# A round's first twelve matmuls go ahead of the wait for the turned maxima, and the projection's second half gets another PSUM bank

## The chip, the core and the metric

The kernel runs on one core of a Trainium2 chip. The metric is the device time of one execution in microseconds; a version's time is the median of several executions. Engines are named as in the profile: PE is the matrix engine (PEld its weight loads), DVE the vector engine, ACT the scalar engine, POOL the GpSimd engine, SP the engine that issues most DMAs. PSUM has eight banks, and each matmul group here fills one of them (128 partitions by 512 floats).

## What is computed

The reference is one gated cross-attention block followed by a mixture-of-experts block, for 8 batches of 512 tokens of width 256. Cut to what matters:

```
x = x + tanh(g_xattn) * attention(layernorm(x), ctx, ctx, mask)   # 16 heads of 16
x = x + tanh(g_ffn)   * moe(layernorm(x))                         # 8 experts, top 2, exact gelu

scores = where(mask == 0, -1e9, q @ k.T / 4);  attn = softmax(scores);  out = attn @ v @ wo.T + bo
probs  = softmax(x @ router_w + router_b);  each token goes to its 2 best experts
out_e  = gelu(x @ up[e].T) @ down[e].T
```

The mask of this input leaves at most 64 keys visible, alike for every query, and the kernel tests that at run time and takes a short path (the functions whose names begin with `few_`). All matrix products are made of three passes with a high and a low part of each operand.

## The kernel before

**Stages.** A start (weights, mask, the first batch's projections), eight rounds for the attention, one for each batch, then the experts. Rounds 0 and 1 are written out, rounds 2 to 6 are a loop in every engine's program, round 7 is written out again (`few_last`). After the rounds the tokens lie sorted by expert in memory, and a long matmul stage works through them. The rounds are a software pipeline: round b finishes the softmax of batch b, makes the output projection and residual of batch b-1 and its second normalisation and routing, ranks and scatters batch b-2, and makes the queries, scores and maxima of batch b+1.

**A round on PE** (`few_body`): scores with keys as rows for batch b into eight banks (`few_shifted(w, 0)` into banks 0 to 3, `few_shifted(w, 1)` into banks 4 to 7), the first half of the output projection (`proj` 0), x of the next batch turned (`turn_x`), the ranks, the second half of the projection (`proj` 1), attention times values (`few_av`), the query projection (`q` 0 and 1), then scores with queries as rows, whose row maxima DVE takes, the denominators, the routing logits, and last the maxima turned (`turn_max`, bank 5). The scores of `few_shifted` are made of twelve matmuls of 32 rows by 512 columns out of keys and queries, and four more that subtract the maximum (`max_w` times `MS`); `MS` is the copy that ACT makes of the turned maxima (`copy_max`, L661). ACT then takes the exponentials bank by bank (L656).

**Order.** Each engine runs its instructions in the order in which they are written. Between engines there are counting semaphores, two for each bank: `full[bank]`, raised when its matmuls have written it, and `free[bank]`, raised when its reader is done. A table gives each item its bank; `take` waits until the item that held the bank before has been read, and `is_read` waits until a given item has been read. So two items in the same bank are tied to each other: `proj` 1 can't begin before DVE has read `proj` 0 (`few_residual`, L1643, which adds the projection to x) if both have the same bank.

**Beside it.** POOL adds the bias to x (L1871) when its DMA has landed, then makes the low part of the attention's output (L1937, twice), which `proj` needs (`ot_ready`). DVE's routing chain (`choose`, L1465 to L1503) and the statistics and Newton steps (`few_stats2`, `newton`) stand between. SP loads the next x when ACT has normalised the last one.

Of the kernel before, what the change touches and what calls it, by code (L numbers as in the profile page):

```python
# [44 lines left out]
def in_turn(items):  # L45
# [14 lines left out]
             (("score", 0, 0), 0), (("score", 0, 1), 1), (("score", 0, 2), 2), (("score", 0, 3), 4),  # L60
             (("score", 1, 0), 6), (("score", 1, 1), 7), (("score", 1, 2), 0), (("score", 1, 3), 1), (("val",), 3), (("max",), 5)]
FEW_ROUND = ([(("st", 0, p), p) for p in range(4)] + [(("st", 1, p), 4 + p) for p in range(4)]
             + [(("proj", 0), 1), (("xt", 0), 0), (("rank",), 2), (("xt", 1), 5), (("proj", 1), 1), (("num", 0), 7), (("den",), 6),
                (("q", 0), 1), (("q", 1), 5), (("num", 1), 2), (("score", 0, 0), 4), (("score", 0, 1), 1), (("den_t",), 6), (("val",), 3),
                (("score", 1, 0), 5), (("score", 1, 1), 0), (("inv", 0), 6), (("score", 0, 2), 4), (("score", 0, 3), 3),
                (("score", 1, 2), 5), (("inv", 1), 1), (("x2t", 0), 4), (("x2t", 1), 7), (("score", 1, 3), 6), (("logits",), 3),
# [42 lines left out]
def xattn_moe(nc, t):  # L109
# [3 lines left out]
    with ExitStack() as ctx:  # L113
# [33 lines left out]
        def sba(name, shape, dt=F32):  # L147
            return sbA.enter_context(nc.sbuf_tensor(name, shape, dt))
# [4 lines left out]
        xt = sba("xt_r", [P, 2, KD, S], F32R)  # L153
# [53 lines left out]
        def sbg(name, shape, dt=F32):  # L207
            return gen.enter_context(nc.sbuf_tensor(name, shape, dt))
# [13 lines left out]
        den = sbg("den", [P, S // 32])  # L222
# [570 lines left out]
        def _(pe):  # L793
            def mm(o, a, b_, start, stop):
                return pe.matmul(o, a, b_, start=start, stop=stop, skip_group_check=True)  # L795
# [28 lines left out]
            def take(w, item, made=(), made_by=None):  # L824

                latest = {}
                for other in made:
                    latest[(made_by or w).bank(other)] = other  # L830
                for bank, other in latest.items():
                    if bank != w.bank(item):
                        pe.wait_ge(free[bank], (made_by or w).before(other) + 1)
                n = w.before(item)
                if not (isinstance(n, int) and n <= 0):
                    pe.wait_ge(free[w.bank(item)], n)
                return ps[:, WORK + w.bank(item), :]

            def give(w, item, ins):
                ins.then_inc(full[w.bank(item)], 1)  # L840
# [8 lines left out]
            def is_read(w, item):  # L849

                pe.wait_ge(free[w.bank(item)], w.before(item) + 1)
# [231 lines left out]

            def few_shifted(w, m):

                if m == 0:
                    is_read(w.prev, ("max",))
                banks = [take(w, ("st", m, p)) for p in range(4)]
                for i, (c, a) in enumerate(((0, 0), (0, 1), (1, 0))):
                    for p in range(4):  # L1090
                        r = slice(32 * p, 32 * p + 32)
                        mm(banks[p], KD4[r, c, m, 2 * p:2 * p + 2, :].rearrange("p h n -> p (h n)"), qb[r, a, m, :], i == 0, False)
                for p in range(4):
                    r = slice(32 * p, 32 * p + 32)
                    give(w, ("st", m, p), mm(banks[p], max_w[r, m, :], MS[r, :], False, True))
# [53 lines left out]
            def few_body(b, w):  # L1149
                def last(item, run, *args):  # L1150
                    run(w, *args) if has(b, -1) else skip(w, [item])

                few_shifted(w, 0)
                few_shifted(w, 1)
                last(("proj", 0), proj, b - 1, 0)
                turn_x(w, b + 1, 0)
                rank(w, b - 2) if has(b, -2) else skip(w, [("rank",)])
                turn_x(w, b + 1, 1)
                last(("proj", 1), proj, b - 1, 1)
                few_av(w, 0)  # L1160
                project(w, ("q", 0))
                project(w, ("q", 1))
                few_av(w, 1)
                few_scores(w, b + 1, 0, 0)
                few_scores(w, b + 1, 0, 1)
                turn_den(w)
                few_values(w)
                few_scores(w, b + 1, 1, 0)
                few_scores(w, b + 1, 1, 1)
                spread(w, b, 0)  # L1170
                few_scores(w, b + 1, 0, 2)
                few_scores(w, b + 1, 0, 3)
                few_scores(w, b + 1, 1, 2)
                spread(w, b, 1)
                turn_x2(w, b - 1) if has(b, -1) else skip(w, [("x2t", 0), ("x2t", 1)])
                few_scores(w, b + 1, 1, 3)
                last(("logits",), logits)
                turn_max(w, [(1, 1), (1, 3)])

            def few_last(w, w_end):  # L1180
                few_shifted(w, 0)
                few_shifted(w, 1)
                projs(w, B - 2)
                few_av(w, 0)
                few_av(w, 1)
                rank(w, B - 3, ("rank", B - 3))
                turn_den(w)
                spread(w, B - 1, 0)
                spread(w, B - 1, 1)
                projs(w_end, B - 1)  # L1190
                turn_x2(w, B - 2, pay_last)
                logits(w)
                rank(w, B - 2)
                turn_x2(w_end, B - 1)
                logits(w_end)
                rank(w_end, B - 1)
# [853 lines left out]
```

## Time and profile before

| what | us |
|---|---|
| median of 3 executions | 738.06 |
| lowest, highest | 736.73, 738.7 |
| the profiled execution, its own time | 735.35 |
| its span in the trace | 733.5 |
| rounds 0 to 7 begin on PE with `few_shifted` (trace) | 41.3 to 232.6 |
| expert stage | about 300 to the end |

The profiled execution took 735.35 us, of which 733.5 us are the span of the trace and 1.85 us lie around it. It was 2.7 us shorter than the median of the three others. In the profile a time is the start of an instruction since the span's start; "idle before" is time in which the engine stood still before it, with what released it.

### The profile page before, as it was taken

Reading aid. Unit: us, or ns where it says so; the run is one execution under the profiler, and the core shown is the slowest. Engines: PE = TensorE matmul, PEld = TensorE weight load, DVE = VectorE, ACT = ScalarE, POOL = GpSimd, SP = SyncE. Lnnn points to the kernel's source line nnn. Section 1 sums busy time; section 2 is a strip of 40 time slices with the busy share of each in tenths; the row PEclk is TensorE's granted clock in tenths of the full one; section 3 lists DMA queues with packets and bytes.
Section 4 is the critical chain, followed back from the end, with each engine's and each line's share of the span. In section 5 each row is a group of like instructions: output and inputs, shape, how many; then the busy total and the mean of one; then the engine's idle time right before and its main releaser. Section 6 shows DMA issues by size and latency. Waiting matters only on the chain.

```text
span 733.5 us, 15429 instructions
## 1 busy us (share of the span) xinstructions
PE 639.5 (87%) x5118; PEld 579.2 (79%) x5119; DVE 407.1 (55%) x1001; ACT 350.9 (48%) x626; POOL 240.4 (33%) x192
## 2 busy tenths in 40 slices
PE   2778998997989640699999999999999999999993
PEld 2546666666667440699999999999999999999993
DVE  5755887888978674345334454345363354333331
ACT  4355555557546340545436464354554454353440
POOL 2401142453455427653313222231322313132231
PEclk9999999999999765799999999999999999999997
DMA  7301323523427216373623535335335223232332
GB/s 243 95 21 36 102 80 96 159 66 105 145 68 258 82 64 215 100 204 53 161 50 44 159 44 162 54 44 155 51 87 117 50 42 49 51 44 46 44 51 22
DMA packets 74651, 68.23 MB, mean 93 GB/s; under 512 B 27648, under 2 KB 69120, under 8 KB 74624
## 3 DMA queue, kind: packets, MB, share of 16 engines
q1 hardware_dynamic: 52176, 33.99, 16.4%
q0 software_dynamic: 14576, 21.36, 15.4%
q10 hardware_dynamic: 7872, 12.58, 5.2%
q8 instruction: 10, 0.16, 0.1%
q14 instruction: 17, 0.14, 0.1%
HBM read 39.87 MB, written 25.02 MB: 88 GB/s over the span
## 4 chain that ended last, share of the span: by engine, by line
PE 70%; DVE 17%; issue 5%; ACT 3%; DMA 2%; POOL 1%; DVEq 1%; POOLq 0%; SPq 0%; ACTq 0%
PE ps L795 65%; PE ps L857 3%; DVE st L1286 2%; PE ps L1255 2%; DVE MX L1611 1%; DVE lg L1470 1%; DVE lg L1483 1%; DMA raw<-in_mask 1%; ACT xn L515 1%; POOL routed L1879 1%; DVE x L1643 1%; DVE lg L1485 1%; DMA routed<-pay,slot_i 1%; DVE nw L1307 1%; DVE nw L1305 1%
## 5 line engine op out<-in xcount | busy, mean ns | idle before, releaser
L795 PE MATMUL ps<-dn_r,hr_r 128*128 128x256 f32 x1728 | 222.4, 280 | 0.0
L795 PE MATMUL ps<-xet_r,up_r 128*128 128x256 f32 x1728 | 212.6, 279 | 3.0 <-DVE xet_r L1792 1.6
L795 PEld LDWEIGHTS ps<-dn_r,hr_r 128*128 128x128 f32 x1728 | 209.5, 188 | 0.0
L1969 POOL DMA_INDIRECT out_rows<-ye,meta x72 | 112.3, 1560 | 296.1 <-DVE ye L1814 275.9
L795 PEld LDWEIGHTS ps<-xet_r,up_r 128*128 128x128 f32 x1728 | 205.1, 189 | 4.8 <-issue 4.8
L1804 DVE TENSOR_TENSOR hr_r<-hf,hr_r 128x512 fp32r<-128x512 f32 x144 | 99.7, 692 | 153.7 <-ACT hf L768 153.7
L767 ACT ACTIVATE hr_r<-ps 128x512 fp32r<-128x512 f32 x144 | 86.6, 601 | 188.6 <-PE ps L795 188.6
L768 ACT ACTIVATE hf<-ps 128x512 f32<-128x512 f32 x144 | 86.1, 598 | 0.0
L1879 POOL DMA_INDIRECT routed<-pay,slot_i x56 | 54.9, 980 | 54.9 <-DVEq L1519 40.0
L1814 DVE TENSOR_SCALAR ye<-ps,meta 128x256 f32<-128x256 f32 x72 | 31.6, 480 | 57.3 <-PE ps L795 52.0
L795 PE MATMUL ps<-KD_r,qb_r 128*128 128x512 f32 x192 | 51.6, 406 | 1.7 <-issue 1.7
L795 PEld LDWEIGHTS ps<-KD_r,qb_r 128*128 128x128 f32 x192 | 33.9, 188 | 14.8 <-issue 7.9
L750 ACT ACTIVATE xet_r<-ps 128x512 fp32r<-128x512 f32 x37 | 22.5, 609 | 47.2 <-PE ps L1210 25.0
L1792 DVE TENSOR_TENSOR xet_r<-ps,xet_r 128x512 fp32r<-128x512 f32 x37 | 25.6, 691 | 33.1 <-ACT xet_r L750 33.1
L1611 DVE TENSOR_REDUCE MX<-ps 128x8 f32<-128x512 f32 x64 | 40.4, 678 | 1.2 <-PE ps L795 1.0
L795 PEld LDWEIGHTS ps<-wo_r,OT_r 128*128 128x128 f32 x192 | 26.4, 210 | 15.5 <-DVE x L1643 6.2
L795 PE MATMUL ps<-wo_r,OT_r 128*128 128x256 f32 x192 | 29.2, 308 | 10.3 <-DVE x L1643 5.0
L1871 POOL TENSOR_TENSOR xres<-xres,gbo_b 128x1024 f32<-128x1024 f32 x7 | 16.5, 2351 | 59.3 <-DMA xres<-in_x 59.0
L656 ACT ACTIVATE prob<-ps 128x512 f32<-128x512 f32 x64 | 32.1, 622 | 4.6 <-PE ps L795 4.6
L1937 POOL TENSOR_TENSOR OT_r<-att,OT_r 128x512 fp32r<-128x512 f32 x14 | 17.7, 1278 | 36.7 <-ACT OT_r L683 36.7
L795 PEld LDWEIGHTS ps<-xt_r,wq_r 128*128 128x128 f32 x96 | 18.8, 203 | 11.5 <-DVE x L1643 4.2
L795 PE MATMUL ps<-xt_r,wq_r 128*128 128x512 f32 x96 | 25.9, 422 | 1.5 <-DVE xt_r L1392 1.5
(177 smaller groups left out, 676.0 us busy)
## 6 DMA issues: line engine op xcount, KB each, us to landing
xe<-routed SPq DMA_DIRECT2D x37, 265.0 KB, 2.7
up_raw<-in_up ACTq DMA_DIRECT2D x6, 1024.0 KB, 6.1
dn_raw<-in_down ACTq DMA_DIRECT2D x6, 1024.0 KB, 8.9
xin<-in_x SPq DMA_DIRECT2D x10, 512.0 KB, 3.5
out_rows<-x SPq DMA_DIRECT2D x8, 512.0 KB, 6.4
xres<-in_x SPq DMA_DIRECT2D x7, 512.0 KB, 5.7
ctv_r<-ct_r SPq DMA_DIRECT2D x16, 128.0 KB
up_raw<-in_up SPq DMA_DIRECT2D x2, 1024.0 KB, 8.6
```

The source lines that it names most:

```text
L656: nc.scalar.activation(prob[:, m, p, :], ps[:, w.bank(item), :], ACT.Exp, scale=SCALE).then_inc(free[w.bank(item)], 1)
L750: nc.scalar.activation(xet[:, 0, :, :], ps[:, 5, :].rearrange("p (k n) -> p k n", k=2), ACT.Copy).then_inc(s["xt_hi"], 1)
L767: nc.scalar.activation(hr[:, 0, p, :], bank, ACT.Gelu)
L768: nc.scalar.activation(hf[:, p, :], bank, ACT.Gelu).then_inc(s["act_f"], 1)
L795: return pe.matmul(o, a, b_, start=start, stop=stop, skip_group_check=True)
L857: ins = pe.transpose(o[:, q * P:(q + 1) * P], src(q), ident[:, :])
L1611: v.tensor_reduce(MX[:, q, :].rearrange("p (g r) -> p g r", r=32)[:, :, 2 * m:2 * m + 2], bank.rearrange("p (g x n) -> p g x n", g=4, x=2) ...
L1792: v.tensor_tensor(xet[:, 1, :, :], ps[:, 5, :].rearrange("p (k n) -> p k n", k=2), xet[:, 0, :, :].bitcast(F32), ALU.subtract).then_inc(s[ ...
L1804: v.tensor_tensor(hr[:, 1, p, :], hf[:, p, :], hr[:, 0, p, :].bitcast(F32), ALU.subtract).then_inc(s["h_lo"], 1)
L1814: ins = v.tensor_scalar(ye[:, half, :], ps[:, 3 + half, 0:D], meta[:, half, bass.ds(e + 1, 1)], None, ALU.mult)
L1879: pool.indirect_dma_start(routed, bass.IndirectOffsetOnAxis(ap=slot_i[:, slots, j, q:q + 1], axis=0), src[:, q, :], None).then_inc(s["scat ...
L1969: pool.indirect_dma_start(out, bass.IndirectOffsetOnAxis(ap=meta[:, half, 0:1].bitcast(I32), axis=0), ye[:, half, :], None, compute_op=ALU ...
```

## The change

Two edits. In the table of a round `proj` 1 stands in bank 3 instead of bank 1. In `few_shifted(w, 0)` the wait until the turned maxima have been read (by ACT's copy into `MS`) moves from ahead of everything to just ahead of the four matmuls that use `MS`. The tables of the start and of round 7 stay; the moved wait is in all eight rounds.

```diff
 FEW_ROUND = ([(("st", 0, p), p) for p in range(4)] + [(("st", 1, p), 4 + p) for p in range(4)]
-             + [(("proj", 0), 1), (("xt", 0), 0), (("rank",), 2), (("xt", 1), 5), (("proj", 1), 1), (("num", 0), 7), (("den",), 6),
+             + [(("proj", 0), 1), (("xt", 0), 0), (("rank",), 2), (("xt", 1), 5), (("proj", 1), 3), (("num", 0), 7), (("den",), 6),
...
             def few_shifted(w, m):
 
-                if m == 0:
-                    is_read(w.prev, ("max",))
                 banks = [take(w, ("st", m, p)) for p in range(4)]
                 for i, (c, a) in enumerate(((0, 0), (0, 1), (1, 0))):
                     for p in range(4):
                         r = slice(32 * p, 32 * p + 32)
                         mm(banks[p], KD4[r, c, m, 2 * p:2 * p + 2, :].rearrange("p h n -> p (h n)"), qb[r, a, m, :], i == 0, False)
+                if m == 0:
+                    is_read(w.prev, ("max",))
                 for p in range(4):
                     r = slice(32 * p, 32 * p + 32)
                     give(w, ("st", m, p), mm(banks[p], max_w[r, m, :], MS[r, :], False, True))
```

PE's program at the top of the loop of rounds 2 to 6, before the change. `work_free5` is the semaphore of the turned maxima's bank, `KD_r` the keys, `qb_r` the queries:

```order
L836 ISA [waits work_free5]
L836 ISA [waits work_free0]
L836 REGISTER_ALU [waits work_free1]
L836 ISA [waits work_free2]
L795 MATMUL ps<-qb_r,KD_r 128x512 [waits work_free3]
L795 MATMUL ps<-qb_r,KD_r 128x512 x11
L795 MATMUL ps<-MS_r,max_w_r 128x512 x4
```

The same place with the change:

```order
L836 ISA [waits work_free0]
L836 REGISTER_ALU [waits work_free1]
L836 REGISTER_ALU [waits work_free2]
L795 MATMUL ps<-qb_r,KD_r 128x512 [waits work_free3]
L795 MATMUL ps<-qb_r,KD_r 128x512 x11
L851 ISA
L795 MATMUL ps<-MS_r,max_w_r 128x512 [waits work_free5]
L795 MATMUL ps<-MS_r,max_w_r 128x512 x3
```

The twelve matmuls out of keys and queries now wait for banks 0 to 3 alone, and the wait for bank 5 stands behind them.

PE's program in the same loop around the second half of the projection (`wo_r,OT_r`), before the change, from the ranks (`Rb`) and the turned x (`xn`) to attention times values (`prob,VD`):

```order
L795 MATMUL ps<-Rb,onesb 128x32
L857 MATMUL ps<-fixed,xn 128x128 [waits work_free5,xn_done]
L857 MATMUL ps<-fixed,xn 128x128 x3
L836 REGISTER_ALU [waits ot_ready]
L795 MATMUL ps<-wo_r,OT_r 128x256 [waits work_free1]
L795 MATMUL ps<-wo_r,OT_r 128x256 x11
```

And with it:

```order
L795 MATMUL ps<-Rb,onesb 128x32
L836 REGISTER_ALU [waits xn_done]
L857 MATMUL ps<-fixed,xn 128x128 [waits work_free5]
L857 MATMUL ps<-fixed,xn 128x128 x3
L795 MATMUL ps<-wo_r,OT_r 128x256 [waits work_free3,ot_ready]
L795 MATMUL ps<-wo_r,OT_r 128x256 x11
```

The projection's second half now waits for bank 3, which ACT's exponentials gave back, instead of bank 1, which DVE's first residual gives back.

## Rows read from the trace of the kernel before

**Rows 1.** The profile's page: busy time by engine, and the chain by engine.

```profile
PE 639.5 (87%) x5118; PEld 579.2 (79%) x5119; DVE 407.1 (55%) x1001; ACT 350.9 (48%) x626; POOL 240.4 (33%) x192
PE 70%; DVE 17%; issue 5%; ACT 3%; DMA 2%; POOL 1%; DVEq 1%; POOLq 0%; SPq 0%; ACTq 0%
```

**Rows 2.** Chain in order of time, 26 to 100 us: start, length, what.

```profile
46.72 8.33 PE ps L795 x50
...
64.30 5.27 PE ps L795 x43
...
70.54 9.90 PE ps L795 x62
```

**Rows 3.** Timeline, opening of round 0: start, length, engine, line, tiles, idle before.

```profile
40.00 0.63 PE L857 MATMUL ps<-fixed,MX 128*128 128x128 f32 x4 [0.99 <-DVE MX L1611]
40.66 0.60 ACT L661 ACTIVATE MS_r<-ps 128x512 fp32r<-128x512 f32 x1 [7.16 <-PE ps L857]
41.31 0.96 PE L795 MATMUL ps<-qb_r,KD_r 32*128 32x512 f32 x12 [0.69 <-ACT MS_r L661]
...
42.11 0.40 PE L795 MATMUL ps<-MS_r,max_w_r 32*128 32x512 f32 x4
```

**Rows 4.** Timeline, opening of round 1.

```profile
64.30 1.09 PE L795 MATMUL ps<-qb_r,KD_r 32*128 32x512 f32 x12 [0.69 <-ACT MS_r L661]
...
64.94 1.29 POOL L1937 TENSOR_TENSOR OT_r<-att,OT_r 128x512 fp32r<-128x512 f32 x1 [2.35 <-ACT OT_r L683]
...
67.45 2.11 PE L795 MATMUL ps<-wo_r,OT_r 128*128 128x256 f32 x12
...
69.70 0.69 DVE L1643 TENSOR_TENSOR x<-ps,xres 128x512 f32<-128x512 f32 x1 [6.82 <-PE ps L795]
...
70.54 1.66 PE L795 MATMUL ps<-wo_r,OT_r 128*128 128x256 f32 x12
```

**Rows 5.** Stretches of 1 us: busy time by engine, granted PE clock, DMA.

```profile
65.00:66.00 1.00, 1.00 (x16) 0.76 (x12) 0.00 (x0) 0.09 (x1) 1.00 (x1) 0.50 0.00 0
...
68.00:69.00 1.00, 1.00 (x9) 1.00 (x8) 0.00 (x0) 1.00 (x3) 0.00 (x0) 0.80 0.00 0
```

**Rows 6.** Chain, 60 to 300 us: DVE's L1470 in rounds 2 to 6.

```profile
117.55 1.58 DVE lg L1470
...
146.22 1.50 DVE lg L1470
...
174.76 1.64 DVE lg L1470
...
203.45 1.54 DVE lg L1470
...
232.05 1.35 DVE lg L1470
```

**Rows 7.** Waits, 91 to 232 us: who waited for whom, total, times, longest.

```profile
PE ps L795 <- ACT MS_r L661: 5.3, 5, 1.1
PE ps L795 <- DVE x L1643: 5.0, 5, 1.1
...
PE ps L857 <- ACT inv_wide L677: 1.4, 5, 0.3
```

**Rows 8.** The same of DVE.

```profile
DVE lg L1465 <- PE ps L795: 6.6, 5, 1.3
```

**Rows 9.** Timeline of the loop: POOL's bias, the projection's second half, DVE's second residual.

```profile
116.71 2.35 POOL L1871 TENSOR_TENSOR xres<-xres,gbo_b 128x1024 f32<-128x1024 f32 x1 [7.48 <-DMA xres<-in_x]
...
125.86 1.69 PE L795 MATMUL ps<-wo_r,OT_r 128*128 128x256 f32 x12 [1.13 <-DVE x L1643]
...
128.36 0.68 DVE L1643 TENSOR_TENSOR x<-ps,xres 128x512 f32<-128x512 f32 x1
```

**Rows 10.** All of L1470: duration in ns, shortest, median, longest.

```profile
L1470 DVE TENSOR_TENSOR lg<-lg,l x8: 192/1412/1632, 90.1 to 273.5; 128x32 f32<-128x32 f32 x8
```

**Rows 11.** Timeline: a round's first matmuls, in two rounds of the loop.

```profile
118.48 0.97 PE L795 MATMUL ps<-qb_r,KD_r 32*128 32x512 f32 x12 [1.05 <-ACT MS_r L661]
...
147.16 1.65 PE L795 MATMUL ps<-qb_r,KD_r 32*128 32x512 f32 x12 [1.05 <-ACT MS_r L661]
```

## Prediction, made before the changed kernel ran

> **What bounds the kernel now.** I read the page first. PE is busy for 87% of the span and holds 70% of the chain [rows 1], which would make every idle gap of PE worth its length. But most of that is the expert stage, which the change doesn't touch. So I went to the chain in order of time, and there the eight rounds are of two kinds.
>
> In rounds 0 and 1 the chain runs along PE: 8.33 us of matmuls from 46.72, then 5.27 us from 64.30 and 9.90 us from 70.54 [rows 2]. The routing of a finished batch doesn't exist yet there, DVE has little to do, and a gap of PE is a gap of the round.
>
> From round 2 on the routing is there and the chain passes to DVE. Its L1470 is on the chain in each round, at 117.55, 146.22, 174.76, 203.45 and 232.05 [rows 6]: a period of 28.5 to 28.7 us. The waits of the loop name what a round of it turns on. The five rounds of the loop show PE idle for ACT's copy of the maxima for 5.3 us and for DVE's residual for 5.0 us [rows 7]; these 10.3 us are what the change aims at. DVE waits for PE in one large way only, for the logits (L1465, 6.6 us in five rounds) [rows 8].
>
> Would DVE get its logits sooner? I say no, for two reasons. First, PE is brought back into step once in every round: it waits for ACT's `inv_wide` (1.4 us, five times) [rows 7], which comes from DVE's Newton steps by way of ACT, and everything up to the logits follows that wait. Whatever PE won at the round's opening, it waits there by that much longer. Second, L1470, two steps behind L1465, is held by POOL: POOL's bias runs from 116.71 to 119.06 [rows 9], and L1470 from 117.55 to 119.13 [rows 6], although its shortest execution takes 0.192 us [rows 10]. POOL starts when its DMA lands, and that DMA is issued when ACT has normalised, after the same Newton steps. The Trainium skill (SBUF — State Buffer, "SBUF: two separate sides") has a rule for this: VectorE with two SBUF inputs and GpSimd share a port pair, and who has it keeps it for its whole instruction. By that rule the trace agrees, L1470 ends within 0.1 us of POOL's end.
>
> The strongest row for this is an accident of the trace. In the round that begins at 147.16 the same twelve matmuls took 1.65 us, where those at 118.48 took 0.97 us [rows 11]. PE lost over half a microsecond at the very place that the change improves, and L1470 came again after 28.54 us, against 28.67 us in the round before [rows 6]. What a loss there doesn't cost, a gain there won't bring.
>
> **The change part by part.** (a) The moved wait in round 0. The maxima have been turned by 40.63, ACT copies them until 41.26, and the twelve matmuls start at 41.31 after 0.69 us idle; the four that need the copy start 0.80 us later, at 42.11 [rows 3]. With the change the twelve may start at 40.63, as banks 0 to 3 have been read by then, and the four at 41.43, later than the copy's end. Gain 42.11 - 41.43 = 0.68 us. If something else delays the twelve (a register step, a weight load) it is less, down to 0; it can't be more than 42.11 - 41.31 = 0.80. I take 0.7.
>
> (b) The same in round 1: idle 0.69 us at 64.30 [rows 4], gain 0.7 by the same working. Ahead of the exponentials ACT has another copy to do, which is done in time at either clock.
>
> (c) `proj` 1 in bank 3 in round 1. DVE's residual ends at 69.70 + 0.69 = 70.39 and the projection begins at 70.54 [rows 4]; PE was busy turning x until shortly before, so this wait is worth 0.1 us here, and at most 0.15. In round 0 there is no projection.
>
> (d) The half-speed stretch. In 65 to 66 the granted clock was 0.50 of full, which is 1.2 GHz against 2.4 GHz, and in 68 to 69 it came back (mean 0.80) [rows 5]. Before it PE had stood idle for 0.69 us at 64.30 [rows 4], and before that it had only four transposes to make. It costs here: the first half of the projection took 2.11 us, against 1.69 us at full clock [rows 4, 9], and the opening's matmuls took longer too. If the stretch stays where it is in time, round 1's opening now lies partly ahead of it. How much can be won is bounded by POOL: the projection needs L1937's result, which ended at 64.94 + 1.29 = 66.23 [rows 4] and moves only with round 0, to 65.5. So the projection can't begin before about 65.6, against 67.45: 1.85 us in all, of which 1.4 are (a) and (b), so 0.45 at most, and 0.42 more (2.11 - 1.69) if the stretch vanishes. If it moves along with the work, nothing. Between 0 and 0.87 I take 0.3, since the lower end is also that of executions without such a stretch.
>
> (e) Rounds 2 to 6, both edits: 0, hidden behind DVE's chain as shown. In the loop `proj` 1 waits 1.13 us at 125.86 and would end 1.13 us sooner than at 127.55 (125.86 + 1.69), but DVE comes to it only at 128.36 [rows 9], 0.81 us after it is ready even now. If the cover were gone the price would be the 10.3 us of [rows 7]. No instruction of weight is added: one wait more on PE for each round, and DVE's second statistics wait on two banks instead of one twice. Nothing new is queued behind a later event: bank 3 was last read by ACT's fourth exponential, long before `proj` 1, and the next item in bank 3 (the values) comes after DVE's residual anyway.
>
> (f) Round 7: its table is the same, and DVE is held there by the same L1470 (1.35 us at 232.05) [rows 6]: 0.
>
> Sum: 0.7 + 0.7 + 0.1 + 0.3 = 1.8 us. The profiled execution took 735.35 us, so it would become 733.5. The median of the three others was 738.06, 2.7 us above it; the same gain from the median gives 736.3 us, and this is my forecast. A change of under 0.3% (2.2 us) can't be told from none by a measurement of this kernel.
>
> **The rivals.** *The gain is in every round.* If PE does set the loop's period, 5.3 + 5.0 us of its waits go [rows 7], and with the 1.8 us the time is 726. For it speaks PE's share of the chain, and that DVE waits 1.3 us for logits in a round [rows 8]. Against it speak the `inv_wide` wait and the slow round at 147.16. The Trainium skill (Perfetto Trace Analysis, "Optimization Strategies" for DMA) puts as the general goal to keep the matrix engine as busy as it can be; by that rule this rival would be the forecast. Chance 0.06.
>
> *The clock decides.* The half-speed stretch may go away in round 1 (1.4 + 0.1 + 0.87 = 2.4 us faster, 735.7), or a new one may fall into rounds 0 or 1. A new one costs up to 0.42 for a projection and 1.65 - 0.97 = 0.68 for each of two groups of twelve matmuls, 1.8 us, which leaves 738.1. Chance of either 0.15.
>
> *It doesn't do what it says.* The turned maxima's transposes, or the weights of the twelve, still hold them back, and only 0.1 us remains: 738.0. Against it speaks that nothing but the four banks' readers stands ahead of the twelve in the changed order. Chance 0.11.
>
> *Slower.* PE now runs ahead, and DVE's routing chain shifts against POOL's passes, so that one more of its steps is held in every round. A held step costs up to 1.632 - 0.192 = 1.44 us [rows 10]; with five rounds and two thirds of that each it is 4.8 us slower, less the 1.8: 741. It decides from the point where L1470 would start before POOL's bias does, 0.84 us sooner than now (117.55 - 116.71), for then L1470 slips through and the next steps meet POOL instead. But both hang on the same Newton steps, and the order on each engine stays as it is. Chance 0.06.
>
> **How the numbers follow.** The forecast has 0.62, with its own range 735.0 to 737.6 from the bounds of (a) to (d) and the 2 us by which the three executions differ. The range over all cases reaches from 734.0 (the clock's better case with a quick set of executions) to 738.9 (nothing gained with a slow one); what is left out is the rival of the whole loop, the slower one, and some of each tail. Faster by over 0.3% takes the whole loop (0.06), half of the clock's case (0.08) and a fifth of the forecast's (0.12): 0.26. Slower takes its rival, 0.06. The rest, 0.68, is within 0.3%.
>
> **What would show it.** In the profile after, the twelve matmuls of rounds 0 and 1 should start right behind the turned maxima, with the exponentials 0.6 to 0.8 us sooner after them; in the loop `proj` 1 should follow the turned x without its 1.13 us, and the query projection should come some 0.8 us sooner. L1470's period should stay at 28.5 to 28.7 us, PE's wait for DVE or `inv_wide` later in the round should grow, and round 2 should begin 1.4 to 2.3 us earlier than before. I am wrong if the period falls, which would mean that the logits came sooner and POOL's bias with them, or if it rises, which would show as longer L1470, L1476 or L1483.

## The result: 2.5 us faster, and rounds 0 and 1 account for it

| | before | after |
|---|---|---|
| median of 11 executions each, same chip, us | 737.51 | 734.87 |
| lowest to highest | 735.73 to 739.38 | 732.77 to 736.47 |
| ratio to before, 95% interval | | 0.9966 (0.9952 to 0.9979) |
| profiled execution, its own time | 735.35 | 735.08 |
| span of that execution | 733.5 | 733.3 |

The ratio is 2.5 us, with an interval of 1.5 to 3.5 us. The forecast was 736.3 us from a median of 738.06, a gain of 1.8 us. Of the 1.4 us between the forecast and 734.87, 0.55 are the starting point (the median before is 737.51 over eleven executions) and 0.8 are the gain. The two profiled executions differ by 0.2 us only, which hides the gain: the one after comes to the experts 2.6 us sooner, and then takes 2.4 us longer over them. So the stages are compared one by one, from the moment at which PE turns the maxima (MX) in one round to the same moment in the next.

| stretch, us | before | after | difference |
|---|---|---|---|
| round 0 | 40.00 to 62.99 | 41.09 to 63.37 | -0.71 |
| round 1 | 62.99 to 89.37 | 63.37 to 87.84 | -1.91 |
| round 2 | 89.37 to 116.80 | 87.84 to 114.63 | -0.64 |
| rounds 3 to 6 | 116.80 to 231.30 | 114.63 to 229.17 | +0.04 |
| round 7, to the experts' first transposes | 231.30 to 297.82 | 229.17 to 295.22 | -0.5 |

The turned maxima at both ends of round 1, before and then after:

```profile
62.99 0.63 PE L857 MATMUL ps<-fixed,MX 128*128 128x128 f32 x4 [1.47 <-DVE MX L1611]
...
89.37 0.63 PE L857 MATMUL ps<-fixed,MX 128*128 128x128 f32 x4
```

```profile
87.84 0.63 PE L857 MATMUL ps<-fixed,MX 128*128 128x128 f32 x4
```

Round 0 starts 1.09 us later in the execution after, ahead of anything the change touches: the start's twelve key projections fell into a stretch at half clock and took 4.57 us instead of 3.00. Rounds 0 and 1 give 2.62 us, about the whole measured gain; whether the 1.1 us of the last three rows belong to the change is a question for the experiments. That the experts, which the change doesn't touch, differ by 2.4 us between two executions shows how little a single pair of totals says.

The shares of the page after (PE busy for 88% of the span and 71% of the chain) read much as in [rows 1] and don't tell of the change. The opening of round 0 does, in the timeline after:

```profile
41.09 0.63 PE L857 MATMUL ps<-fixed,MX 128*128 128x128 f32 x4 [1.22 <-DVE MX L1611]
41.65 0.96 PE L795 MATMUL ps<-qb_r,KD_r 32*128 32x512 f32 x12
41.76 0.60 ACT L661 ACTIVATE MS_r<-ps 128x512 fp32r<-128x512 f32 x1 [5.85 <-PE ps L857]
42.45 0.47 PE L795 MATMUL ps<-MS_r,max_w_r 32*128 32x512 f32 x4
```

Against [rows 3]: from MX the four matmuls that need ACT's copy start after 1.36 us instead of 2.11. The 0.69 us of idle are gone, and the copy runs beside the twelve. Round 1, the timeline after:

```profile
63.37 0.63 PE L857 MATMUL ps<-fixed,MX 128*128 128x128 f32 x4 [1.48 <-DVE MX L1611]
63.93 0.97 PE L795 MATMUL ps<-qb_r,KD_r 32*128 32x512 f32 x12
...
66.66 1.70 PE L795 MATMUL ps<-wo_r,OT_r 128*128 128x256 f32 x12 [0.54 <-POOL OT_r L1937]
...
68.50 0.69 DVE L1643 TENSOR_TENSOR x<-ps,xres 128x512 f32<-128x512 f32 x1 [5.23 <-PE ps L795]
...
68.99 1.67 PE L795 MATMUL ps<-wo_r,OT_r 128*128 128x256 f32 x12
```

From MX, `proj` 0 starts after 3.29 us (before 4.46) and `proj` 1 after 5.62 us (before 7.55, [rows 4]); the round ends 1.91 us sooner, so all of it stands here. `proj` 1 starts at 68.99, before DVE's residual ends at 69.19, which bank 1 would not have let it do. And the clock, in stretches of 1 us after (busy time of PE, PEld, DVE, ACT, POOL, then granted clock, DMA share, GB/s):

```profile
65.00:66.00 1.00, 1.00 (x20) 0.60 (x16) 0.00 (x0) 0.87 (x3) 0.67 (x1) 1.00 0.00 0
66.00:67.00 1.00, 0.46 (x6) 0.34 (x3) 0.00 (x0) 1.00 (x3) 0.61 (x1) 1.00 0.03 8
```

Full clock, 2.4 GHz, where [rows 5] has 0.50. PE didn't stand idle for ACT's copy ahead of it.

The loop, timeline after:

```profile
114.97 2.39 POOL L1871 TENSOR_TENSOR xres<-xres,gbo_b 128x1024 f32<-128x1024 f32 x1 [7.83 <-DMA xres<-in_x]
...
115.38 2.04 DVE L1470 TENSOR_TENSOR lg<-lg,l 128x32 f32<-128x32 f32 x1
...
119.94 1.74 PE L795 MATMUL ps<-wo_r,OT_r 128*128 128x256 f32 x12 [2.47 <-POOL OT_r L1937]
...
123.25 2.38 PE L795 MATMUL ps<-wo_r,OT_r 128*128 128x256 f32 x12
```

And of its waits, 91 to 230 us (who, for whom: us in total, times, longest):

```profile
PE ps L795 <- POOL OT_r L1937: 9.1, 5, 2.5
DVE lg L1465 <- PE ps L795: 6.6, 5, 1.3
PE ps L857 <- ACT inv_wide L677: 1.1, 5, 0.2
```

The 5.3 us for ACT's copy and the 5.0 us for DVE's residual of [rows 7] are gone, and the wait for POOL's low part (L1937) has grown to 9.1 us. Before, it was:

```profile
PE ps L795 <- POOL OT_r L1937: 2.2, 2, 1.1
```

PE arrives sooner and waits for the next in line. DVE's wait for the logits is 6.6 us, to the digit what [rows 8] has. L1470 still ends with POOL's bias (117.42 against 117.36). POOL's bias started at 114.97, 143.52, 172.10, 200.53 and 228.88, a period of 28.35 to 28.58 us, against 28.40 to 28.68 before.

### The profile page after: what moved, and what is told of

Same layout as the page of the kernel before. It is cut to its first block, busy times and chain, and to the rows that moved or that the text cites. A ratio compares the mean times of both kernels' runs of the same rounds, so it can differ in the third digit from the quotient of the medians.

```text
span 733.3 us, 15409 instructions
## 1 busy us (share of the span) xinstructions
PE 644.6 (88%) x5118; PEld 584.8 (80%) x5119; DVE 406.5 (55%) x1001; ACT 350.6 (48%) x626; POOL 241.6 (33%) x192
## 4 chain that ended last, share of the span: by engine, by line
PE 71%; DVE 15%; issue 5%; ACT 3%; DMA 3%; POOL 2%; DVEq 1%; POOLq 0%; SPq 0%; ACTq 0%
PE ps L795 66%; PE ps L857 2%; PE ps L1255 2%; DVE st L1286 2%; DVE MX L1611 1%; DMA raw<-in_mask 1%; DVE lg L1470 1%; DVE lg L1483 1%; ACT xn L515 1%; POOL routed L1879 1%; DMA xres<-in_x 1%; DMA routed<-pay,slot_i 1%; DVE xt_r L1392 1%; DVE x L1643 1%; ACT prob L656 1%
## 5 line engine op out<-in xcount | busy, mean ns | idle before, releaser
L795 PE MATMUL ps<-xet_r,up_r 128*128 128x256 f32 x1728 | 214.8, 281 | 3.1 <-DVE xet_r L1792 1.6
L795 PEld LDWEIGHTS ps<-xet_r,up_r 128*128 128x128 f32 x1728 | 207.4, 190 | 4.9 <-issue 4.9
L795 PE MATMUL ps<-wo_r,OT_r 128*128 128x256 f32 x192 | 32.7, 334 | 14.0 <-POOL OT_r L1937 10.5
L750 ACT ACTIVATE xet_r<-ps 128x512 fp32r<-128x512 f32 x37 | 22.5, 608 | 45.6 <-PE ps L1210 24.2
L795 PEld LDWEIGHTS ps<-wo_r,OT_r 128*128 128x128 f32 x192 | 29.9, 236 | 17.6 <-ACT prob L656 11.2
L1937 POOL TENSOR_TENSOR OT_r<-att,OT_r 128x512 fp32r<-128x512 f32 x14 | 17.6, 1271 | 36.0 <-ACT OT_r L683 36.0
```

What stands on the lines that cost most here:

```text
L750: nc.scalar.activation(xet[:, 0, :, :], ps[:, 5, :].rearrange("p (k n) -> p k n", k=2), ACT.Copy).then_inc(s["xt_hi"], 1)
L1937: g_.tensor_tensor(OT[:, 1, m, :], att[:, m, :], OT[:, 0, m, :].bitcast(F32), ALU.subtract).then_inc(s["ot_ready"], 1)
```

## The experiments

Medians are over 4 to 12 executions; the ratio, with its 95% interval, is to the kernel before on the same chip (three groups of kernels, with 737.34, 737.53 and 736.19 us for the kernel before).

**The two edits apart.** The wait moved and the projection left in bank 1:

```diff
-             + [(("proj", 0), 1), (("xt", 0), 0), (("rank",), 2), (("xt", 1), 5), (("proj", 1), 3), (("num", 0), 7), (("den",), 6),
+             + [(("proj", 0), 1), (("xt", 0), 0), (("rank",), 2), (("xt", 1), 5), (("proj", 1), 1), (("num", 0), 7), (("den",), 6),
```

> The moved wait alone; the projection's second half stays in bank 1. My theory (rounds 0 and 1 are bound by PE, the loop by DVE with POOL): the two openings of 0.7 us each and what the clock gives back in round 1 are all here, so about 1.4 to 2.2 us faster than before, and slightly slower than the full change by 0.1 to 0.35 us (its second projection waits for the residual in round 1, which ended at 69.19 in the profile after, where the projection had begun at 68.99). In the loop PE still waits for DVE's residual some 1.1 us per round and L1470's period is 28.5 to 28.7 us. Rival 1 (both edits pay in the loop): the moved wait gives half of it. Rival 2 (the gain is noise of the clock): within 0.5 us of before.

735.90 us, 0.9977 (0.9963 to 0.9991). The time is as expected. The loop's period isn't: POOL's bias came every 27.7 to 28.6 us in this profile, without the other edit, and below is why.

The bank alone, with the wait where it was:

```diff
             def few_shifted(w, m):
+                if m == 0:
+                    is_read(w.prev, ("max",))
                 banks = [take(w, ("st", m, p)) for p in range(4)]
...
-                if m == 0:
-                    is_read(w.prev, ("max",))
                 for p in range(4):
```

> The bank alone; the wait for the turned maxima stays ahead of everything. My theory: 0.1 us in round 1 where the half-speed stretch falls into its opening, 0.35 us where it doesn't, and nothing in the loop though PE's 1.1 us wait for the residual goes in each of its rounds: 0.1 to 0.4 us faster than before, not to be told from none. Rival (the bank's waits in the loop count): up to 5 us faster.

737.62 us, 0.9998 (0.9984 to 1.0013). Round 1 of both profiles gives what the times can't resolve. With the wait alone:

```profile
65.08 0.63 PE L857 MATMUL ps<-fixed,MX 128*128 128x128 f32 x4 [1.47 <-DVE MX L1611]
...
89.88 0.64 PE L857 MATMUL ps<-fixed,MX 128*128 128x128 f32 x4
```

With the bank alone:

```profile
63.42 0.63 PE L857 MATMUL ps<-fixed,MX 128*128 128x128 f32 x4 [1.47 <-DVE MX L1611]
64.74 1.09 PE L795 MATMUL ps<-qb_r,KD_r 32*128 32x512 f32 x12 [0.69 <-ACT MS_r L661]
...
89.47 0.64 PE L857 MATMUL ps<-fixed,MX 128*128 128x128 f32 x4
```

MX to MX that is a table of two by two for round 1:

| round 1, us | wait ahead | wait moved |
|---|---|---|
| bank 1 | 26.38 (before) | 24.80 |
| bank 3 | 26.05 | 24.47 (after) |

The bank is worth 0.33 us in both columns, the wait 1.58 in both rows. Later kernels of this study repeat the table: 26.39 and 24.81 us with bank 1, 26.07 and 24.45 with bank 3. Of the 1.58, 0.71 is what the same edit brings in round 0, where before and after run at full clock; the other 0.87 is the half-speed stretch. With the bank alone it is there as before:

```profile
66.00:67.00 1.00, 1.00 (x16) 0.78 (x12) 0.00 (x0) 0.66 (x2) 0.66 (x1) 0.50 0.00 0
```

Of the thirteen profiles of this study, the four kernels that wait for the copy in round 1 have a granted clock of 0.50 there, and the nine that don't have 1.00. In the profile with the wait alone such a stretch fell into round 0 instead (47 to 51 us), and that round took 23.97 us, 1.7 more than after. So a stretch costs 0.9 us in the one place and 1.7 in the other, and executions differ in where it falls. Three of the nine profiles with the moved wait have one in round 0, which then took 23.96 to 23.99 us instead of 22.3; of the four that wait one has it there, at 23.52 instead of 23.0. What the moved wait gives back of the clock is therefore 0.87 us where round 0 stays free of a stretch; over the thirteen profiles I estimate it at 0.87 - 0.57 + 0.13 = 0.4 us (three of nine times 1.7, and one of four times 0.5).

**Only in rounds 0 and 1.** The bank as in the change; the wait moved in rounds 0 and 1, and left ahead in the loop and in round 7:

```diff
-                if m == 0:
+                if m == 0 and not late:
+                    is_read(w.prev, ("max",))
...
+                if m == 0 and late:
                     is_read(w.prev, ("max",))
...
-                few_shifted(w, 0)
+                few_shifted(w, 0, late=isinstance(b, int))
```

> The full change, but the wait for the turned maxima moves only in rounds 0 and 1, which are written out; in the loop and in round 7 it stays ahead of everything. My theory: all of the gain is in the two openings, so the time is that of the full change within 0.5 us, some 2.5 us faster than before. Rival (the moved wait also pays in the loop, 1.05 us of PE's wait per round): up to 5 us slower than the full change.

735.23 us, 0.9968 (0.9954 to 0.9982): the full change's 0.9966. The moved wait in rounds 2 to 7 brings nothing that can be measured. The two intervals leave room for a microsecond, though, so the 0.64 us of round 2 are not settled by this.

**The price of PE's time at the opening.** If a gain of 0.7 us is worth nothing in the loop, a loss should cost nothing either. The first twelve matmuls are made three times over, in rounds 2 to 6 alone (each pass starts the sum anew, so the output stays the same):

```diff
-                for i, (c, a) in enumerate(((0, 0), (0, 1), (1, 0))):
+                for i, (c, a) in [*enumerate(((0, 0), (0, 1), (1, 0)))] * times:
...
-                few_shifted(w, 0)
+                few_shifted(w, 0, times=3 if not isinstance(b, int) else 1)
```

> The full change, and in rounds 2 to 6 the first twelve matmuls of the opening are made three times over (the first pass starts the sum anew each time, so the result is the same): 24 matmuls more ahead of the four that use the maxima, about 24 x 0.062 = 1.5 us more of PE in each of five rounds, 7.4 us in all. My theory: the loop turns on DVE and POOL and PE has more than this to spare, so the time is that of the full change within 0.5 us, and L1470's period stays at 28.5 to 28.7 us. Rival (PE sets the loop's period, or nearly): up to 7 us slower than the full change.

734.30 us, 0.9965 (0.9948 to 0.9982), the full change's ratio again, with this in each of the five rounds:

```profile
114.59 0.64 PE L857 MATMUL ps<-fixed,MX 128*128 128x128 f32 x4
115.16 2.36 PE L795 MATMUL ps<-qb_r,KD_r 32*128 32x512 f32 x36
```

1.4 us more of PE in each of five rounds, 7 us in all, and no cost that the time shows. The same in rounds 0 and 1 instead:

> The same threefold matmuls, in rounds 0 and 1 instead of 2 to 6: about 1.5 us more of PE in each of two rounds. My theory: here PE is the chain, so nearly all of it is paid, 2.5 to 3 us slower than the full change, which is near the time before. Rival (PE isn't the bound there either, and the gain came from elsewhere): same time as the full change.

736.01 us, 0.9989 (0.9975 to 1.0003), which is 1.7 us more than the full change. In the profile round 0 took 23.61 us (+1.33) and round 1 25.79 us (+1.32), for matmuls that took 1.4 us longer:

```profile
39.96 0.63 PE L857 MATMUL ps<-fixed,MX 128*128 128x128 f32 x4 [0.99 <-DVE MX L1611]
40.52 2.36 PE L795 MATMUL ps<-qb_r,KD_r 32*128 32x512 f32 x36
...
89.36 0.64 PE L857 MATMUL ps<-fixed,MX 128*128 128x128 f32 x4
```

That is a price of nearly one for one in rounds 0 and 1, and of nothing in the loop. The median shows 1.7 us of these 2.65; the intervals overlap too far to say more.

**What sets the loop's period.** In the kernel with 36 matmuls in the loop, something else moved: POOL's bias came after 28.4, 27.3, 27.4 and 28.6 us. SP's issue of the load it waits for, POOL's bias, and L1470, in two neighbouring rounds:

```profile
137.21 0.37 SPq L386 DMA_DIRECT2D xres<-in_x  x1
165.56 0.37 SPq L386 DMA_DIRECT2D xres<-in_x  x1
```

```profile
142.90 2.39 POOL L1871 TENSOR_TENSOR xres<-xres,gbo_b 128x1024 f32<-128x1024 f32 x1 [7.36 <-DMA xres<-in_x]
170.23 2.35 POOL L1871 TENSOR_TENSOR xres<-xres,gbo_b 128x1024 f32<-128x1024 f32 x1 [6.33 <-DMA xres<-in_x]
```

```profile
143.97 1.37 DVE L1470 TENSOR_TENSOR lg<-lg,l 128x32 f32<-128x32 f32 x1
172.33 0.29 DVE L1470 TENSOR_TENSOR lg<-lg,l 128x32 f32<-128x32 f32 x1
```

From issue to POOL's start it took 5.69 us in one round and 4.67 in the next. With the quicker load POOL is nearly done when L1470 comes, L1470 takes 0.29 us instead of 1.37, and the round is 1 us shorter. So a loop of dependence runs through the DMA: Newton steps, ACT's normalised x, SP's issue, the load, POOL's bias, the hold on L1470, DVE's routing, and Newton again. All profiles with SP's order as it was bear this out. From the start of POOL's bias to SP's next issue, and from there to the next bias, the periods that end in rounds 3 to 6 are made of:

| kernel | bias to issue, us | issue to bias, us |
|---|---|---|
| before | 22.61 to 22.69 | 5.77 to 6.07 |
| after | 22.61 to 22.68 | 5.74 to 5.96 |
| wait moved alone | 22.52 to 22.64 | 5.07 to 5.82 |
| bank alone | 22.60 to 22.68 | 5.33 to 5.91 |
| 36 matmuls in the loop | 22.63 to 22.70 | 4.67 to 5.91 |

The first column is the same within 0.2 us with either edit, with both, with neither, and with 1.4 us more of PE (22.5 to 22.8 us in the two profiles not listed). This shows more sharply than the times that PE's opening isn't on the loop's path. The second column is what makes periods differ. To break the loop, SP issues the residual's load and the store ahead of the next x's load, which waits for ACT; here on top of the full change:

```diff
                 few_keys(b + 1)
-                load_x(b + 3, x_row(b, 3))
                 if has(b, -1):
                     for i in range(2):
                         wait_reg(sp, free[w.bank(("proj", i))], w.before(("proj", i)) + 1)
                     load_xres(b)
                     store_x1(b - 1)
+                load_x(b + 3, x_row(b, 3))
```

> The full change, and SP issues the load of xres (and the store of x1) ahead of the load of the x three batches on instead of behind it, so as soon as DVE has made both residuals. New theory: a round of the loop turns on the chain ACT's xn, SP's issue of xres, its DMA (4.7 to 6.1 us from issue to POOL's start in the profiles so far), POOL's bias, the hold on L1470, and DVE's routing and Newton steps back to ACT; the loop's period follows that DMA's latency (27.3 us where it took 4.7, 28.6 where it took 6.0). With the load issued some 9 us earlier POOL's bias falls where DVE has no instruction that it holds, L1470 takes 0.2 to 0.3 us and L1483 is held about 1 us at most: period 26.5 to 27.2 us, 7 to 11 us faster than the full change. Rival 1 (PE is the bound just behind it): period stays above 28. Rival 2 (the earlier load collides with POOL's scatter and with the keys' loads): ACT's second normalisation waits longer and half or more of it is lost.

727.36 us, 0.9855 (0.9832 to 0.9877), at the lower end of what was expected. Only the last kernel below is as fast. POOL's bias in two rounds, and L1470 behind the first of them:

```profile
136.28 2.40 POOL L1871 TENSOR_TENSOR xres<-xres,gbo_b 128x1024 f32<-128x1024 f32 x1
163.25 2.39 POOL L1871 TENSOR_TENSOR xres<-xres,gbo_b 128x1024 f32<-128x1024 f32 x1
```

```profile
144.47 0.19 DVE L1470 TENSOR_TENSOR lg<-lg,l 128x32 f32<-128x32 f32 x1
```

The bias ends 5.8 us before L1470 starts, which takes 0.19 us in every round, and the period is 27.0 to 27.2 us. The edit also moves the store ahead and the next x's load back, and no run parts these from the earlier residual load. Nor is POOL's hold gone altogether. In round 1 the earlier bias met the last Newton step, which takes 0.17 us elsewhere:

```profile
78.12 2.37 POOL L1871 TENSOR_TENSOR xres<-xres,gbo_b 128x1024 f32<-128x1024 f32 x1 [11.66 <-DMA xres<-in_x]
78.18 2.33 DVE L1309 SCALAR_TENSOR_TENSOR nw<-mv,nw 128x8 f32<-128x8 f32 x1
```

That round took 26.61 us instead of 24.47. The same reordering on the kernel before:

> The same order of SP's DMAs, on the kernel before, without the studied change. New theory: DVE still sets the loop's period, so this gains as much as on the changed kernel, and the difference of the two is the 2.5 us of rounds 0 and 1. Rival (with POOL out of the way PE's openings come onto the path in the loop too): the difference grows to 5 us and more, and the studied change would have paid in the loop only after this one.

732.74 us, 0.9926 (0.9901 to 0.9951). The reordering alone brings 5.5 us by the ratio (4.8 between the medians), and on top of it the change brings another 5.2 by the ratios (5.4 between the medians) instead of 2.5. The ratios alone are too wide to part 5.2 from 2.5, but the profiles say where this gain stands: rounds 2 to 6 took 138.8 us here and 135.0 with the change, where before and after differ by 0.6. Once POOL's bias no longer holds L1470, PE's opening counts in the loop as well. To see that by itself, the reordered kernel got the three-fold matmuls of rounds 2 to 6:

> The full change with the earlier xres load, and the opening's first twelve matmuls three times over in rounds 2 to 6 (24 more matmuls, 1.4 us more of PE per round, as 36 took 2.36 us against 0.96 for 12). If DVE's chain still sets the period, the time is that of the version without them within 0.5 us. If PE's opening has come onto the path, it is up to 7 us slower.

731.53 us, 0.9915 (0.9897 to 0.9933), 4.2 us slower than without them. What cost nothing now costs 0.8 us a round.

Which of the two edits is it there? The bank alone with the reordering, then the moved wait alone with it:

> SP's earlier xres load with the bank alone; the wait for the turned maxima ahead of everything. With POOL's bias out of the way the studied change was worth 5.4 us against 2.5 with it. If the loop then turns on the opening of PE (the idle time before the twelve matmuls and the exponentials behind them), nearly all of these 5.4 us belong to the moved wait and this kernel is within 1 us of the one with neither edit, 732 to 733. If the second projection's wait for the residual counts, it is 729 to 731.

> SP's earlier xres load with the moved wait alone; the projection's second half in bank 1, behind DVE's residual. If the opening is what counts, it is within 1 us of the version with both edits, 727 to 728.5; if the bank counts in the loop too, 729 to 731.

731.54 us, 0.9941 (0.9916 to 0.9965), and 729.73 us, 0.9918 (0.9888 to 0.9947). By the times neither can be told from the reordering alone (0.9926); both together can (0.9855). That doesn't show that the edits work only together, since the intervals are wide. By the profiles rounds 2 to 6 took 138.8 us with neither, 136.7 with the bank, 136.6 with the moved wait and 135.0 with both, so each gives more than half of the 3.8 by itself. These are single profiles, and half-speed stretches fell into some of their loops and not into others, so how the two edits add up stays open. In the kernel with the moved wait alone PE waited 3.8 us in the loop for DVE's residual, and with the bank alone 5.3 us for ACT's copy:

```profile
PE ps L795 <- DVE x L1643: 3.8, 5, 0.8
```

```profile
PE ps L795 <- ACT MS_r L661: 5.3, 5, 1.1
```

In the reordered kernel with both edits L1483, a later step of the routing, was still held by POOL (1.12 us against 0.19). The last kernel lets ACT make the second half of the attention's output earlier, so that POOL is done sooner:

```diff
                 attended(w, 0)
+                attended(w, 1)
                 copy_max(w)
                 if has(b, -1):
                     exp_logits(b - 1)
-                attended(w, 1)
```

> Both edits, the earlier xres load, and ACT makes the high part of the attention's second half right behind the first's, ahead of its copy of the maxima and of the exponential of the logits. POOL's second low part then starts when its first ends, some 2 us sooner, and is over before L1483, which it held for 0.93 us in each round; it holds L1470 instead, for up to 0.5 us. 0.4 us gained in each of the rounds 1 to 6, 2 to 3 us in all, if that hold is on the chain; nothing if PE or DVE's later wait takes it back; slower by up to 1 us if ACT's copy of the maxima comes later by it.

726.68 us, 0.9861 (0.9832 to 0.9890), not to be told from 0.9855. The hold moved from L1483 to L1470:

```profile
143.92 2.50 POOL L1937 TENSOR_TENSOR OT_r<-att,OT_r 128x512 fp32r<-128x512 f32 x2 [4.78 <-ACT OT_r L683]
```

```profile
145.85 0.61 DVE L1470 TENSOR_TENSOR lg<-lg,l 128x32 f32<-128x32 f32 x1
```

Held are 0.42 us instead of 0.93, and the 0.5 us a round that this should have freed don't show in the time. They show in the profile in part. Rounds 2, 5 and 6 took 26.4 to 26.5 us, against 26.9 to 27.2 in the kernel without this edit. Rounds 3 and 4, in whose openings the granted clock fell to 0.50 (119 to 122 and 146 to 149 us), took 27.3 and 27.0. The five together are 1.4 us shorter, less than the intervals of the times resolve. In round 1 POOL's bias held a Newton step for over 2 us here too.

## Why the forecast held, and where it was thin

**(a) and (b), the moved wait in rounds 0 and 1, 0.7 each.** Round 0 became 0.71 us shorter, and in round 1 the four matmuls start 1.36 us behind MX as in round 0. The tripled matmuls confirm the ground for it from the other side: a loss there costs 1.3 us for 1.4. Right.

**(c), the bank in round 1, 0.1 and at most 0.15.** Mis-sized: it measured 0.33 us twice, and 0.32 and 0.36 us in the later kernels, above the upper bound. The working took 0.15 us between the residual's end and `proj` 1 as the most that the wait could cost. PE's turns of x stood before it, recorded at 69.41 for 1.03 us before and at 68.20 for 1.04 us after. With the bank free `proj` 1 started 0.79 us behind their start, inside their recorded time; before it was 1.13 us. The bound should have come from start to start of PE's work, not from the gap.

**(d), the half-speed stretch, 0.3 between 0 and 0.87.** Mis-sized: in the profiles the stretch left round 1 whenever the wait had, and took the whole 0.87 with it. The upper end was worked out rightly: `proj` 0 came 0.46 us sooner beyond the 0.71, and ran 0.41 us shorter. Over all thirteen profiles the term is nearer to 0.4, as a stretch in round 0 takes back part of it, so for a median 0.3 was not far off, if for another reason than the text's. Terms as measured in the two profiles: 0.71 + 0.71 + 0.33 + 0.87 = 2.62 us in rounds 0 and 1, against 1.8 foretold and 2.5 of the ratio. The better half of the rival *the clock decides* (2.4 us) came nearer to this than the forecast. The gain is 0.34%, just beyond the 0.3% that the text called too small to tell from none; it gave 0.26 to a gain of over 0.3% and 0.68 to staying within.

**(e), rounds 2 to 6, nothing.** Right for rounds 3 to 6, which took 114.50 us before and 114.54 after. The change limited to the first rounds is as fast as the full one, 7 us more of PE's work are free, and the 22.6 us from POOL's bias to SP's next issue didn't move with either edit. Round 2 took 0.64 us less: at its opening L1470 took 0.92 us before, beside POOL's pass behind the bias, and 0.19 after, ahead of that pass. With SP's order as it was, it ran free or nearly so (0.19 to 0.29 us) in the four profiles that have both edits in rounds 0 and 1, and was held (0.92 to 1.12 us) in the three with one or none. So this small gain probably belongs to the change, outside the forecast's terms; times with intervals of about a microsecond to either side can't confirm it. The 10.3 us of PE's waits went where the text said they would, into another wait. It said DVE or `inv_wide`, and it was POOL's low part (2.2 us before, 9.1 after): PE now comes to `proj` 0 up to 2.47 us too soon, while `inv_wide` went from 1.4 to 1.1 us. The period, 28.35 to 28.58 us, lies up to 0.15 us below the foretold 28.5 to 28.7. What the text took as fixed, though, is set by the latency of a load. It named the hold on L1470 and that POOL starts when its DMA lands, but not that the load's time alone moves the period between 27.3 and 28.6 us. That this chain is the bound was only argued there; the constant 22.6 us and the load taken out of it, worth 5.5 us, show it.

**(f), round 7, nothing.** Right within the measurement: the change limited to rounds 0 and 1 leaves round 7 as it was, and is as fast as the full one. The 0.5 us by which the stretch from its opening to the experts is shorter in the profile after are less than the intervals resolve, and I don't put them down to the change.

**The rivals.** *Gain in every round*, 726, is refuted for this kernel by the tripled matmuls. With the residual's load issued first, it comes true in part: 5.2 us instead of 2.5. The Trainium skill's general goal of keeping the matrix engine as busy as it can be (Perfetto Trace Analysis, "Optimization Strategies") would have made this rival the forecast. The trace doesn't agree with that for the kernel studied, where the tripled matmuls of the loop cost nothing (734.30 us), and agrees with it for the reordered one, where they cost 4.2 us. *Doesn't do what it says* is refuted by the opening's rows. *Slower*: the order on POOL and DVE stayed, and the held time of L1470 (1.39 to 2.04 us in the five rounds after, against 1.34 to 1.63) grew by more than 0.1 us in one round only, where L1470 came 0.41 us behind POOL's start, nearer to the point at which it would slip through.

The hold itself was read rightly. L1470 ended 0.06 us behind POOL's bias in the kernel after, and takes 0.19 us with the bias out of the way. With that the trace agrees with the Trainium skill (SBUF — State Buffer, "SBUF: two separate sides"), by which, of VectorE with two SBUF inputs and a GpSimd instruction that reads SBUF, the one that has the shared port pair keeps it for its whole instruction.

## What to carry to other kernels

An idle gap is worth its length only in the stages whose chain it lies on. Read that from the period of a step in each stage, and test it by making the engine's work longer: a loss that costs nothing foretells a gain that brings nothing. Where two engines' waits hide behind a third, take away the third first (here the order of two DMA issues, 5.5 us), and then the edits that measured little may be worth more than before (here 5.2 us instead of 2.5). Look afterwards where the moved work has landed: POOL's bias met another step of DVE in round 1.

## What was not expected

- The residual's load of 512 KB that POOL waits for took 4.7 to 6.4 us from its issue to POOL's start while SP's order was as before, and 5.7 and 4.7 us in neighbouring rounds of one kernel. Each microsecond of it was about one of the round.
- Where the half-speed stretches fall differs from execution to execution: 29 to 32 us in the profile after, none there before, 47 to 51 with the wait alone. It isn't only idleness of PE that goes with them. With the reordering and the moved wait alone, the clock was at 0.50 at an opening at which PE was fully busy and hadn't waited for the copy:

```profile
143.00:144.00 1.00, 1.00 (x16) 0.78 (x16) 0.48 (x3) 1.00 (x3) 0.00 (x0) 0.55 0.00 0
144.00:145.00 1.00, 1.00 (x16) 0.84 (x12) 0.90 (x4) 0.52 (x2) 0.73 (x1) 0.50 0.00 0
```

That the half-speed stretch of round 1 went whenever the wait was moved is shown for these kernels; that the clock stays up elsewhere isn't, as round 0 shows. Why, no run here settles.
